# Constant products in three pauses of an attention, and a reordered turn and end of a routed expert layer

**Trace summary.** How to read it: one execution, slowest core, us unless ns; L and a number is a source line. 1 busy time by engine, 2 the same in 40 slices (tenths; PEclk the granted TensorE clock), 3 DMA queues, 4 the chain that set the end, 5 groups by cost and what they waited for, 6 DMA issues and landing times.

```text
span 356.4 us, 10606 instructions
## 1 busy us (share of the span) xinstructions
PE 272.5 (76%) x2494; PEld 226.6 (64%) x2494; DVE 267.2 (75%) x1019; ACT 176.8 (50%) x492; POOL 179.0 (50%) x323
## 2 busy tenths in 40 slices
PE   4897889899899771412194999999999999999400
PEld 1664556666676550301081799999999999999400
DVE  5776352579989969787662599998899889898456
ACT  2344644477767554310011466676777776666100
POOL 7014430210477577777740166445776767777300
PEclk9698878999999785555555999999999999999855
DMA  3799999930011111119998754333443343431196
GB/s 59 144 353 354 349 350 292 243 73 2 3 55 56 32 53 53 54 53 203 192 170 189 203 151 118 96 92 88 103 107 101 97 103 99 101 100 40 32 370 210
DMA packets 64432, 49.41 MB, mean 139 GB/s; under 512 B 7482, under 2 KB 60281, under 8 KB 64377
## 3 DMA queue, kind: packets, MB, share of 16 engines
q1 hardware_dynamic: 53386, 36.96, 40.5%
q0 software_dynamic: 4096, 8.53, 7.7%
q10 hardware_dynamic: 6894, 3.29, 4.3%
HBM read 30.46 MB, written 18.29 MB: 137 GB/s over the span
## 4 chain that ended last, share of the span: by engine, by line
PE 63%; DVE 18%; issue 5%; ACTq 5%; ACT 4%; DMA 3%; POOL 1%; DVEq 0%; SPq 0%; POOLq 0%
PE scores L877 9%; PE routed L886 8%; PE context L886 7%; PE turned L877 4%; PE projected L877 4%; PE scores L870 4%; PE scores L687 3%; PE scores L704 3%; DVE h L1644 3%; ACTq L1133 3%; ACTq L1130 2%; PE context L721 2%; PE scores L707 2%; PE scores L858 2%; PE projected L658 2%
## 5 line engine op out<-in xcount | busy, mean ns | idle before, releaser
L534 POOL DMA_INDIRECT dispatched_rows<-experts,pick_row x64 | 64.0, 999 | 24.8 <-issue 17.6
L566 POOL DMA_INDIRECT expert_outputs<-stage_area,block_rows_i x64 | 64.1, 1002 | 18.6 <-POOL block_rows_i L564 17.5
L1161 ACT ACTIVATE stage_area<-scores,stage_area 128x128 f32<-128x128 f32 x128 | 47.0, 368 | 46.3 <-PE scores L877 40.9
L1155 ACT COPY stage_area<-experts 128x258 f32 x128 | 51.6, 405 | 3.4 <-issue 2.1
L877 PE MATMUL scores<-stage_area 128*128 128x128 f32 x256 | 52.3, 286 | 0.5 <-DVE stage_area L1597 0.4
L877 PEld LDWEIGHTS scores<-stage_area 128*128 128x128 f32 x256 | 40.3, 197 | 2.7 <-DVE stage_area L1597 2.6
L1597 DVE COPY stage_area<-scores 128x128 f32<-128x128 f32 x128 | 35.8, 280 | 7.9 <-PE scores L870 7.8
L886 PE MATMUL routed<-experts,stage_area 128*128 x256 | 39.4, 276 | 0.4 <-ACT stage_area L1161 0.4
L886 PE MATMUL context<-experts,stage_area 128*128 x256 | 39.4, 276 | 0.1
L1302 DVE TENSOR_REDUCE stage_area<-scores 128x4 f32<-128x512 f32 x32 | 21.6, 683 | 21.1 <-PE scores L687 21.0
L870 PE MATMUL scores<-ident,stage_area 128*128 128x128 f32 x128 | 34.9, 273 | 0.0
(11 more groups left out here) (274 smaller groups left out, 593.7 us busy)
## 6 DMA issues: line engine op xcount, KB each, us to landing
experts<-in_L_ffn_W_dram SPq DMA_DIRECT2D x12, 1024.0 KB, 11.9
stage_area<-dispatched_rows SPq DMA_DIRECT2D x128, 66.0 KB
dispatched_rows<-pad_rows SPq DMA_DIRECT2D x4, 1056.0 KB
experts<-expert_outputs SPq DMA_DIRECT2D x4, 1024.0 KB, 9.0
experts<-in_L_ffn_W_dram SPq DMA_DIRECT2D x18, 128.0 KB
dispatched_rows<-pad_rows SPq DMA_DIRECT2D x33, 66.0 KB
dispatched_rows<-pad_rows ACTq DMA_DIRECT2D x32, 66.0 KB
experts<-in_L_ffn_W_dram SPq DMA_DIRECT2D x2, 896.0 KB, 11.2
```

The lines of the kernel that those rows point to most:

```text
L534: nc.gpsimd.indirect_dma_start(x_rows, bass.IndirectOffsetOnAxis(ap=pick_row[:, c % 2, q, j:j + 1], axis=0), payload[:, c % 2, q, j, :], N ...
L566: nc.gpsimd.indirect_dma_start(y_rows, bass.IndirectOffsetOnAxis(ap=block_rows_i[:, b:b + 1], axis=0), y_blocks[:, b, :], None).then_inc(s ...
L1155: nc.scalar.copy(w_now[:, t % W_BUFS, :], experts[:, bass.ds(e, 1), 0:FF + FC].squeeze(1)).then_inc(s("w1_now"), 1)
L1161: nc.scalar.activation(hT_t[:, t % 2, 0, :], h_bank[0][t % 2][:, 0:128], ACT.Relu, bias=w_now[:, t % W_BUFS, FF:FF + 1]).then_inc(s("hT0"), 1)
```

**Timings so far.**

| what | value |
|---|---|
| time of the kernel before | 356.9 us median of 3 runs (356.4 to 359.58) |
| the profiled execution | 358.19 us; its span 356.4 us |
| busy share of the span | PE 76%, PE weight loads 64%, DVE 75%, ACT 50%, POOL 50% |
| granted clock of PE, 28 to 32, 34 to 38, 42 to 48, 50 to 56 and 58 to 70 us | 1.00, 0.50, 1.00, 0.50, 1.00 |
| start of PE's turned maxima (L696), batches 0 to 5 | 31.67, 38.81, 43.65, 51.39, 58.38, 63.95 us |
| granted clock from 150 to 194 us, and from 202 to 330 us | 0.50, 1.00 |
| last combine weights (DVE, L1579) | end at 173.7 us |
| the tasks of the experts | 197.35 to about 333 us |
| DMA from 170 to 178 and from 337 to 345 us | 190 and 308 GB/s |

**Computes.**

```python
h = layernorm(token_table[x] + pos_table + spatial(x) * mask)       # 2048 tokens x 128
h = h + layernorm(attention(layernorm(h)) + layernorm(h))           # 8 heads of 16
xt = layernorm(h)
c1 = top-2 softmax weights of xt @ g1                               # 8 groups
c2 = top-2 softmax weights of xt @ g2[g]                            # 8 experts in each group
for each token, and each of its 4 picks (g, e):
    y = relu(xt @ W1[g, e] + b1[g, e]) @ W2[g, e] + b2[g, e]        # 128 -> 256 -> 128
    h = h + c1[g] * c2[g, e] * y
```

**Patch.** PE gets products of constants (`spin`, with results that nothing reads) ahead of the turned maxima of batch 0, at the start of batch 1, and ahead of the queries and keys made in batch 3. ACT issues no pads any more: SP issues 32 of them ahead of the first row loads and 32 between the row loads of the rounds 1 and 2. PE, ACT and DVE load their table registers before the bias products and not after them, the memsets of `y_blocks` stand in another order among the biases, and 10 instead of 14 products of constants stand ahead of the first task. The end is cut into eight parts instead of four, and POOL adds up two of them.

```diff
@@ -75,12 +75,12 @@
     BLOCK_WORDS, BLOCK_BITS = 43, 7
     EXPERTS_FULL = 48
     FIRST_ROWS = 4
-    WARM, SPINS = 5, 14
+    WARM, SPINS = 5, 10
     W_BUFS = 4
     PR = 8
-    BY_SP = 4
-    PADS_EARLY = 3
+    PADS_EARLY = 4
     LATE = 9
+    BACK, BY_POOL = 2, (1, 4)
     assert T == P and D == P and FC == 2
 
     x_rows = nc.dram_tensor("dispatched_rows", [NE * REGION + P, ROWLEN], F32, kind="Internal").ap()
@@ -226,7 +226,7 @@
         word_e = take([1, EXPERT_WORDS])
         word_b = take([1, BLOCK_WORDS])
 
-        y_in = experts[:].rearrange("p e w -> p (e w)")[:, 0:N * PICKS].rearrange("p (c n) -> p c n", c=NCH)
+        y_in = experts[:].rearrange("p e w -> p (e w)")[:, 0:N * PICKS].rearrange("p (c n) -> p c n", c=B // BACK)
 
         xfT = sb("xfT", [P, CH, P])
         pos, gam_t, bet_t = (xfT[:, q, :] for q in range(3))
@@ -403,16 +403,22 @@
                 ge(sp, "rows_kept", (it - 1) * RING + r + 1)
                 sp.dma_start(x_t[:, r, :], x_rows[bass.ds(row, P), :]).then_inc(s(f"tile_loaded{r}"), 16)
 
+            def pad_regs_in(k):
+                sp.load(pad_regs, pad_at[0:1, k * PR:(k + 1) * PR])
+
+            def pad(k, r):
+                row = sp.snap(pad_regs[r], min_val=0, max_val=NE * REGION - P)
+                sp.dma_start(x_rows[bass.ds(row, P), :], pad_rows[:]).then_inc(s(f"padded{k // 2}"), 16)
+
             sp.wait_ge(s("table_ready"), 1)
-            for k in range(BY_SP):
-                sp.load(pad_regs, pad_at[0:1, k * PR:(k + 1) * PR])
+            for k in range(PADS_EARLY):
+                pad_regs_in(k)
                 for r in range(PR):
-                    row = sp.snap(pad_regs[r], min_val=0, max_val=NE * REGION - P)
-                    sp.dma_start(x_rows[bass.ds(row, P), :], pad_rows[:]).then_inc(
-                        s("padded_first" if k < 2 else "padded_rest"), 16)
+                    pad(k, r)
             sp.wait_ge(s("table_ready"), TABLES)
             sp.load(row_regs, tab_r[0:1, 0:RING])
-            sp.wait_ge(s("padded_first"), 16 * (5 + 2 * PR))
+            sp.wait_ge(s("padded_first"), 16 * 5)
+            sp.wait_ge(s("padded0"), 16 * 2 * PR)
             for k in range(2):
                 sp.wait_ge(s(f"dispatched{k}"), 16 * PICKS * sum(ROUTED[k::2]))
             sp.wait_ge(s("combine"), RC)
@@ -424,17 +430,28 @@
                     late_half(sp, NE - LATE + (r - FIRST_ROWS) // 2, (r - FIRST_ROWS) % 2)
             for k in range(RING - FIRST_ROWS, 2 * LATE):
                 late_half(sp, NE - LATE + k // 2, k % 2)
-            sp.wait_ge(s("padded_rest"), 16 * (NE - 2 * PR))
-            with sp.Fori(1, NT // RING) as it:
+            rounds = NE // RING
+            for it in range(1, rounds):
+
+                sp.load(row_regs, tab_r[0:1, it * RING:(it + 1) * RING])
+                sp.wait_ge(s(f"padded{it}"), 16 * 2 * PR)
+                for r in range(RING):
+                    rows_in(it, r)
+                    k = PADS_EARLY + 2 * (it - 1) + r // PR
+                    if k < NE // PR:
+                        if r % PR == 0:
+                            pad_regs_in(k)
+                        pad(k, r % PR)
+            with sp.Fori(rounds, NT // RING) as it:
                 sp.load(row_regs, tab_r[0:1, bass.ds(it * RING, RING)])
                 for r in range(RING):
                     rows_in(it, r)
 
             sp.wait_ge(s("y_stored"), 16 * NB)
-            for c in range(NCH):
-                sp.dma_start(y_in[:, c, :].rearrange("p (q n) -> p q n", q=CH),
-                             y_rows[c * CH * P * PICKS:(c + 1) * CH * P * PICKS, :].rearrange(
-                                 "(q p j) d -> p q (j d)", j=PICKS, q=CH)).then_inc(s(f"y_in{c}"), 16)
+            for c in range(B // BACK):
+                sp.dma_start(y_in[:, c, :].rearrange("p (q n) -> p q n", q=BACK),
+                             y_rows[c * BACK * P * PICKS:(c + 1) * BACK * P * PICKS, :].rearrange(
+                                 "(q p j) d -> p q (j d)", j=PICKS, q=BACK)).then_inc(s(f"y_in{c}"), 16)
 
 
         @block.gpsimd
@@ -567,6 +584,16 @@
                     y_rows, bass.IndirectOffsetOnAxis(ap=block_rows_i[:, b:b + 1], axis=0),
                     y_blocks[:, b, :], None).then_inc(s("y_stored"), 16)
 
+            pool.wait_ge(s("bias_added"), NCH)
+            for i, c in enumerate(BY_POOL):
+                pool.wait_ge(s(f"y_in{c}"), 16)
+                picks = y_in[:, c, :].rearrange("p (q j d) -> p q j d", q=BACK, j=PICKS)
+                hc = h[:, c * BACK:(c + 1) * BACK, :]
+                for j in range(PICKS):
+                    if j:
+                        pool.wait_ge(s("summed_pool"), PICKS * i + j)
+                    nc.gpsimd.tensor_tensor(hc, hc, picks[:, :, j, :], ALU.add).then_inc(s("summed_pool"), 1)
+
 
         @block.tensor
         def _(pe):
@@ -594,10 +621,10 @@
                                            start=False, stop=(q == CH - 1))
                 ins.then_inc(s("embedded"), CH)
 
-            def spin(n):
+            def spin(n, bank=None):
 
                 for i in range(n):
-                    nc.tensor.matmul(scores[:, 2, :], ones[:], ones[:].unsqueeze(1).broadcast_to([P, 4, P]), start=True,
+                    nc.tensor.matmul(scores[:, 2, :] if bank is None else bank[:, :], ones[:], ones[:].unsqueeze(1).broadcast_to([P, 4, P]), start=True,
                                      stop=True)
 
             pe.wait_ge(s("ident_ready"), 1)
@@ -690,6 +717,7 @@
             def max_turned(b):
                 if b == 0:
                     pe.wait_ge(s("emb_done"), 2 * CH)
+                    spin(5, OB)
                 pe.wait_ge(s("neg_max"), 2 * b + 2)
 
                 ge(pe, "cxT", b - 2)
@@ -798,6 +826,8 @@
                 ins.then_inc(s("rank_ps"), 1)
 
             def batch(n):
+                if n == 1:
+                    spin(3, OB)
                 if n < B:
                     scores_for_max(n, 0)
                     scores_for_max(n, 1)
@@ -812,6 +842,9 @@
                 if n < B and n % 2 == 0:
                     values_turned(n // 2)
                 elif n < B - 1 and n % 2 == 1:
+                    if n == 3:
+                        pe.wait_ge(s("emb_done"), B)
+                        spin(6, RB)
                     queries_keys((n + 1) // 2)
                 if n < B:
                     max_turned(n)
@@ -859,6 +892,9 @@
                                            combT[:, c % 2, 128 * q:128 * q + 128], b2_sb[:], start=True, stop=True)
                 ins.then_inc(s("bias_ps"), 1)
 
+            regs = [pe.alloc_register(f"expert_p{r}") for r in range(EXPERT_WORDS)]
+            pe.wait_ge(s("table_ready"), TABLES)
+            pe.load(regs, tab_e[0:1, :])
             combine_turned(0)
             for c in range(NCH):
                 if c + 1 < NCH:
@@ -887,11 +923,8 @@
                                            start=(k == 0), stop=(k == FC - 1))
                 ins.then_inc(s("y_ps"), 1)
 
-            regs = [pe.alloc_register(f"expert_p{r}") for r in range(EXPERT_WORDS)]
-            pe.wait_ge(s("table_ready"), TABLES)
             pe.wait_ge(s("experts_in"), 16 * 2 * -(-(NE - LATE) // E))
             pe.wait_ge(s("bias_added"), NCH)
-            pe.load(regs, tab_e[0:1, :])
             pe.wait_ge(s("nearly_sent"), 1)
             for i in range(SPINS):
                 nc.tensor.matmul(scores[:, 2, :], ones[:], ones[:].unsqueeze(1).broadcast_to([P, 4, P]), start=True,
@@ -1122,24 +1155,13 @@
                 ge(act, "bias_ps", c - 1)
                 nc.scalar.copy(combT[:, c % 2, :], scores[0:NE, 2 * (c % 2), :]).then_inc(s("combT"), 1)
 
-            act.wait_ge(s("table_ready"), 1)
             regs = [act.alloc_register(f"expert{r}") for r in range(EXPERT_WORDS)]
 
-            def pads(k):
-                lo = (BY_SP + k) * PR
-                act.load(regs[0:PR], pad_at[0:1, lo:lo + PR])
-                for r in range(PR):
-                    row = act.snap(regs[r], min_val=0, max_val=NE * REGION - P)
-                    act.dma_start(x_rows[bass.ds(row, P), :], pad_rows[:]).then_inc(s("padded_rest"), 16)
-
-            for k in range(PADS_EARLY):
-                pads(k)
+            act.wait_ge(s("table_ready"), TABLES)
+            act.load(regs, tab_e[0:1, :])
             for c in range(NCH):
                 combT_copy(c)
-            for k in range(PADS_EARLY, NE // PR - BY_SP):
-                pads(k)
-
-            act.wait_ge(s("table_ready"), TABLES)
+
             act.wait_ge(s("experts_in"), 16 * 2 * -(-(NE - LATE) // E))
             act.wait_ge(s("b1T"), 2 * FC)
             for k in range(2):
@@ -1161,7 +1183,6 @@
                 nc.scalar.activation(hT_t[:, t % 2, 0, :], h_bank[0][t % 2][:, 0:128], ACT.Relu,
                                      bias=w_now[:, t % W_BUFS, FF:FF + 1]).then_inc(s("hT0"), 1)
 
-            act.load(regs, tab_e[0:1, :])
             for t in range(AHEAD):
```

(41 more changed lines are left out.)

**Effect.** Run time went up by 1.6%.

The changed kernel took 363.7 us (median of 4 runs, 362.96 to 364.58) against 358.0 us before in the same comparison: 1.016 times the time before, with a 95% interval of 1.010 to 1.022. I had predicted 345 us.

A forecast was written before the change was run, and what follows sets the result against it. It took PE's slow attention batches, the gates before the first task and the end's 4.2 MB read as bounds: 356.9 - 3.5 - 7.0 - 1.5 = 344.9 us. It predicted 345 us, between 341.5 and 349.5.

The forecast's parts named there:

- three gains: Savings forecast in the attention (3.5 us), the turn to the experts (7.0 us) and the end (1.5 us).
- the case that came true: Strongest way to be slower: SP feeds row loads of rounds 1 and 2 late, PE waits, 360 us; slower 0.02.
- The attention, 3.5 us: Products of constants fill PE's pauses before three slow batches and keep its clock up: 1.5 + 0.8 + 1.2 us.
- The turn to the experts, 7.0 us: First task starts near 190 us, not 197.35 us: 7.5 us gained, less up to 1 us for a clock fall.
- the gate that was named: Before the first task, SP's first row load, issued at 187.91 us after 32 early pads, ends last.
- a pause of PE behind the warming products: Between warming products and first row, PE's clock might fall, taking up to 1 us off the turn's gain.
- The other 32 pads go between the row loads, which run 16 tasks ahead: In the tasks, SP issues the later 32 pads between row loads that run 16 tasks ahead; no time counted.
- The end, 1.5 us: After the last product, halves come sooner and GpSimd takes a quarter; reading 4.2 MB bounds it, so 1.5 us gained.

**Why the prediction was wrong.**

It forecast 345 us from three gains. It also named the case that came true, SP late with the row loads, PE waiting some 15 us and 360 us in all, but gave "slower" a chance of 0.02. The kernel took 363.7 us against 358.0 us before. The main cause is SP's instruction stream. SP loads the rows of the 128 tasks in rounds of 16, one row load for each task; between the 32 row loads of the rounds 1 and 2 it now also issues 32 pads and loads their addresses into registers, and the tasks wait for their rows. With those 32 pads back on ACT (and ACT's own table load behind them again) and all the rest of the change kept, the kernel took 350.6 us, so this part costs 13.1 us.

1. **The attention, 3.5 us: it held, and was larger.** The forecast was that products of constants in PE's pauses keep its clock at the upper level in three slow batches. The granted clock was 1.00 in every stretch from 28 to 70 us, where it had been 0.50 from 34 to 38 and from 50 to 56 us, and the queries of batch 4 took 0.70 us where they took 1.22 us. The first pad is issued 5.0 us earlier, and on the kernel before these products alone gave 353.8 us in place of 358.1 us. The 5.0 us compare two single executions: in the seven traces with these products the first pad is issued between 152.5 and 155.1 us, 4.5 to 7.0 us earlier than in the one trace of the kernel before. So the split between attention and turn is good to 1 or 2 us.

2. **The turn to the experts, 7.0 us: the gain came and was larger, but not by the gate that was named.** Beyond the attention's part the first task starts 8.3 us earlier (184.0 against 197.4 us, less 5.0 us). The forecast named SP's first row load as the gate that ends last, with a pause of PE behind the warming products. In the trace the row load was issued at 179.97 us, right after the last dispatched rows had landed, and the last bias was added at 179.7 us; the 10 warming products took 4.43 us from there, longer than the row needed, so PE's own work ended last, and there was no pause. SP also came to the row load sooner than the forecast had it: its 32 early pads took 22.9 us, and 25.8 us in the kernel before, where ACT issues pads too.

3. **"The other 32 pads go between the row loads, which run 16 tasks ahead": this step failed.** It took a ring of 16 rows for a lead of 16 tasks. Round 0 is issued at one row per 1.00 us, because halves of late experts' weights go between the rows; 6 more halves and a register load follow. So round 1 began at 206.99 us in the kernel before, 7.4 us before its first row was needed (197.35 + 16 x 1.07 = 214.4 us), and the change used this lead up: the tasks start 13.3 us earlier and round 1 only 7.1 us earlier, at 199.92 us, when 184.03 + 16 x 1.07 = 201.1 us is when its first row is needed and a row takes 1.85 us to land. From there SP needs 1.18 us for a row and a pad, against 1.07 us for a task, and 1.7 us more for each of four loads of 8 registers. Rounds 1 and 2 took 25.8 and 24.7 us for 17.1 us of tasks. The prices could be had from the trace before: 0.53 us from one pad to the next in SP's 25.81 us, loads of 8 registers of 2.0 to 2.8 us between them, and 0.54 us from one row load to the next. That is 16 x (0.54 + 0.53) + 2 x 2.5 = 22 us for a round of 17.1 us of tasks. I used these prices ahead of the tasks and did not add them up within a round. The lost lead alone would have cost little: a row issued at 199.92 us is there at 201.8 us, 0.7 us late by this estimate, and with row loads alone SP catches up, as it does with the later pads back on ACT (round 1 at 200.23 us, all tasks in 136.8 us).

4. **Where this sets the end.** From the first row load of round 3 to PE's last product it is 88.3 us in the changed kernel (250.44 to 338.70 us), 88.2 us with the pads' writes cut to one row each (245.22 to 333.39 us) and 88.2 us with the addresses loaded at once (249.76 to 337.91 us). Round 3 is the first without anything between its row loads. The moment at which SP is through with its 32 pads sets the end, whether the first task began at 184.0, 187.0 or 187.6 us. So the 8.3 us of the turn could not reach the end.

5. **Traffic is not the cause.** With the real pads on ACT and, between SP's row loads, the same issues but writes of 528 bytes, the kernel still took 360.9 us, 10.3 of the 13.1 us. The rounds 1 and 2 were 3.7 us shorter in that trace: 2.6 us is the shorter issue of such writes (32 x 0.08 us), and 1.0 us are waits until pads had landed, which were gone. From 200 to 210 us the DMA share was 0.42, against 0.65 before in the same stretch.

6. **The clock fell, within the same time.** Behind stretches in which PE waited for rows (busy 2.41 us of the 4 us from 200 us, and 2.29 us of the 4 us from 228 us), its granted clock was 0.60 from 204 to 208 us and 0.57 from 232 to 236 us. As the rows set the pace, this lies within the 18.1 us that the tasks grew (154.7 us in place of 136.6 us), and not on top of them; 10.7 of the 18.1 us are waits of PE for rows in the trace.

7. **The end, 1.5 us: it failed.** The forecast was that smaller parts come sooner and that GpSimd takes a quarter of the additions. From the last product to the end of the span it took 22.8 us against 22.5 us. DVE's additions of 256 values took 0.44 us, and 0.84 us while GpSimd was adding, so giving GpSimd a quarter bought nothing; without GpSimd, 32 additions of half the size took 13.79 us against 11.21 us for 16, and the end took 22.6 us in eight parts and in four. What the smaller first part brought (it was added 3.8 us behind the issue of its read and not 5.9 us) went into the larger number of additions. The Trainium skill, in "SBUF — State Buffer", section "SBUF: two separate sides", says that VectorE with two inputs in SBUF and a GpSimd instruction that reads SBUF lock each other out of a shared port pair for a whole instruction; the 0.84 us against 0.44 us agree with it.

With the 32 addresses of the later pads loaded at once, ahead of the first row load, the load took 6.61 us where a load of 8 took 1.72 us. The rounds 1 and 2 were 3.4 and 3.2 us shorter, but the first row came later, and the kernel stayed at 363.2 us. The Trainium skill, in "Runtime: NRT & Kernel Launch", section "Instruction fetch mechanics", gives about 200 ns for each register of a TENSOR_LOAD. These two loads, from SBUF, agree with it, at 0.21 us for each register; loads of 16 row numbers in the same kernels, at 0.06 to 0.08 us, do not.

**What to carry to other kernels.**

Before work is put on a queue that "runs ahead", add up what one turn of its loop costs, issue, semaphore waits and register loads included, and compare it with one turn of the consumer; a ring's depth is a lead only if the queue has had time to fill it. A small write can cost a busy queue nearly as much as a large one: here SP spent 0.27 us to issue a write of one row of 528 bytes and 0.35 us for one of 128 rows. Where two changes each give several microseconds and a third takes them back, time them apart: the products in the attention and the turn were worth 7.5 us together (350.6 against 358.1 us), once the later pads stayed where they were.

**What the runs showed of the hardware.**

- In one kernel a load of 8 pad addresses into SP's registers took 1.72 us and one of 32 took 6.61 us, 0.21 us for each register. In the kernel before, where ACT loads and issues pads at the same time, SP's loads of 8 took 1.99 to 2.82 us. A load of 16 row numbers into the same engine took only 0.97 to 1.26 us, 0.06 to 0.08 us each. Why the two differ is open.
- SP spent 0.35 us to issue a write of 128 rows of 528 bytes and 0.27 us for a write of one; with the row load between two such writes, it took 1.18 and 1.10 us from one to the next.
- DVE's additions took 0.70 us for 512 values in each partition and 0.44 us for 256, and 0.84 us for 256 while GpSimd added too.
